# A decoder layer's feed-forward part: first and last tiles' butterfly stages on two engines, the last Hadamard ahead of a down projection, the last y on two engines

**Profiler page.** How to read it: one execution, slowest core, us unless ns; L and a number is a source line. 1 busy time by engine, 2 the same in 40 slices (tenths; PEclk the granted TensorE clock), 3 DMA queues, 4 the chain that set the end, 5 groups by cost and what they waited for, 6 DMA issues and landing times. The chain is left out here.

```text
span 1348.5 us, 14689 instructions
## 1 busy us (share of the span) xinstructions
PE 1180.7 (88%) x5274; PEld 594.1 (44%) x5306; DVE 842.8 (63%) x1059; ACT 648.6 (48%) x1064; POOL 755.8 (56%) x423
## 2 busy tenths in 40 slices
PE   6999897978899999999999999988658888888865
PEld 2443433444444454445444454433225545555443
DVE  1778586865666656666666556752367777677562
ACT  0153445430555555465546555454325564655553
POOL 2010011100699888988888898879425565564561
PEclk9999898997899999999999999988979999999997
DMA  9375263404401113112121211040020000000000
GB/s 345 119 306 179 70 202 96 170 34 121 129 13 32 38 27 98 25 36 48 27 74 25 48 36 37 14 135 1 0 68 1 17 9 16 17 9 17 17 16 16
DMA packets 43927, 90.53 MB, mean 67 GB/s; under 512 B 6424, under 2 KB 22684, under 8 KB 43184
## 3 DMA queue, kind: packets, MB, share of 16 engines
q1 hardware_dynamic: 33840, 53.59, 13.7%
q0 software_dynamic: 6112, 32.27, 6.7%
q10 hardware_dynamic: 3904, 3.74, 0.9%
HBM read 59.15 MB, written 12.47 MB: 53 GB/s over the span
## 5 line engine op out<-in xcount | busy, mean ns | idle before, releaser
L816 POOL TENSOR_TENSOR c_acc<-c_acc,c_probs 128x1024 f32<-128x1024 f32 x186 | 435.6, 2376 | 8.4 <-ACT c_probs L864 7.7
L864 ACT ACTIVATE c_probs<-c_ps_s 128x512 f32<-128x512 f32 x512 | 295.1, 599 | 244.1 <-PE c_ps_s L983 229.0
L1053 DVE TENSOR_REDUCE c_mx<-c_ps_mx 128x1 f32<-128x1024 f32 x256 | 303.9, 1213 | 160.0 <-PE c_ps_mx L972 158.6
L983 PE MATMUL c_ps_s<-c_q,c_k 128*128 128x512 f32 x512 | 273.7, 556 | 24.6 <-ACT c_probs L864 13.9
L310 PE MATMUL a_ps_qkv<-a_w_qkv,a_xT 128*128 128x512 f32 x384 | 175.3, 617 | 13.7 <-DMA a_xT<-in_xT_t 7.6
L972 PE MATMUL c_ps_mx<-c_k,c_q 101*128 101x512 f32 x512 | 172.6, 419 | 5.4 <-DMA c_q<-parts_later 2.8
L983 PEld LDWEIGHTS c_ps_s<-c_q,c_k 128*128 128x128 f32 x512 | 94.9, 191 | 185.8 <-ACT c_probs L864 108.5
L997 PE MATMUL c_ps_pv<-c_probs,parts_later 128*32 128x512 f32 x1024 | 138.1, 612 | 0.9 <-ACT c_probs L864 0.9
L816 POOL TENSOR_TENSOR c_acc<-c_probs 128x1024 f32<-128x1024 f32 x32 | 75.3, 2376 | 111.6 <-PE c_ps_job L938 63.5
L310 PEld LDWEIGHTS a_ps_qkv<-a_w_qkv,a_xT 128*128 128x128 f32 x384 | 75.8, 199 | 109.1 <-issue 93.7
L972 PEld LDWEIGHTS c_ps_mx<-c_k,c_q 101*128 101x128 f32 x512 | 98.4, 197 | 50.6 <-issue 24.1
(11 more groups left out here) (171 smaller groups left out, 1725.2 us busy)
## 6 DMA issues: line engine op xcount, KB each, us to landing
parts_later<-in_w_ffn POOLq DMA_DIRECT2D x32, 768.0 KB, 6.5
c_q<-parts_later SPq DMA_DIRECT2D x188, 64.0 KB, 2.0
ctxT<-in_ctxT SPq DMA_DIRECT2D x4, 2048.0 KB, 9.2
w_quantized<-a_w_ints POOLq DMA_DIRECT2D x18, 384.0 KB, 3.3
c_k<-parts_later SPq DMA_DIRECT2D x48, 128.0 KB
out<-f_res SPq DMA_DIRECT2D x16, 256.0 KB, 2.0
a_w_qkv<-in_w_qkv SPq DMA_DIRECT2D x3, 1024.0 KB, 11.3
a_xT<-in_xT_t SPq DMA_DIRECT2D x12, 256.0 KB, 5.6
```

The source lines that it names most:

```text
L816: nc.gpsimd.tensor_tensor(to, old, pair_tile(n), ALU.add).then_inc(summed, 1)
L864: nc.scalar.activation(exp_tile(n), ps_s[n % 2][:], ACT.Exp).then_inc(exp_done, 1)
L983: nc.tensor.matmul(ps_s[n % 2][:], k[:, g, kt * P:(kt + 1) * P], q[:, g, j, :], start=True, stop=True).then_inc(s_done, 1)
L1053: nc.vector.tensor_reduce(out=mx[:, i % 2, m:m + 1], in_=ps_mx[m % 2][:], axis=AX.X, op=ALU.max).then_inc(mx_taken, 1)
```

**Starting point.**

| | before |
|---|---|
| median of 3 runs | 1349.82 us (1349.17 to 1352.15) |
| profiled execution, its own time | 1350.31 us |
| its span | 1348.5 us |
| mean granted TensorE clock | 0.961 |
| TensorE, weight loads | 1180.7 us (88%), 594.1 us (44%) |
| VectorE, ScalarE, GpSimd | 842.8 us (63%), 648.6 us (48%), 755.8 us (56%) |

**Reference program.**

```python
def act_quant(x):            # per row
    scale = 128 / clip(max(abs(x)), EPS)
    return clip(round(x * scale), -128, 127) / scale

def weight_quant(w):         # ternary
    scale = 1.0 / clip(mean(abs(w)), EPS)
    return clip(round(w * scale), -1, 1) / scale

def bitlinear(x, w):
    return einsum('bsh,oh->bso', act_quant(x), weight_quant(w))

gate = bitlinear(x, w_gate)                    # 512 -> 2048
up = bitlinear(x, w_up)                        # 512 -> 2048
h = silu(gate) * up
y = fwht(h)                                    # Walsh-Hadamard over 2048, / sqrt(2048)
x = layernorm(x + bitlinear(y, w_down))        # 2048 -> 512
```

**Patch.** The last two butterfly stages of tile 0 and of tile 15 are divided: GpSimd keeps the subtractions and VectorE takes the additions. Around tile 0, VectorE's chunks of tile 1's product are placed between those pieces. VectorE's own stages of tile 15 come before tile 13's residual. In the last two turns the order is written out anew: TensorE transposes tile 15's butterfly result (`last_transposes`) after tile 14's Hadamard, applies the Hadamard matrix to it (`last_blocks`) as soon as tile 14's y has been rounded out of PSUM, and then does the two down projections (`late_down`) one after the other. The first half of y of tiles 14 and 15 is rounded and clipped by ScalarE (`first_half`), the second by VectorE (`second_half`). Tile 15's y transposes go to the banks of gate and up.

```diff
@@ -1190,6 +1190,8 @@
         stats_ready = sem("stats_ready")
         moments_ready = sem("moments_ready")
         rstd_step = sem("rstd_step")
+        late_rounded = [sem(f"late_rounded{n}") for n in range(2)]
+        late_under = [sem(f"late_under{n}") for n in range(2)]
         res_ready = sem("res_ready")
         stored = [sem(f"stored{n}") for n in range(2)]
         step = sem("step")
@@ -1207,16 +1209,32 @@
             has_x = j + 3 < TILES
             return {"mixed": n, "x": 4, "y": 4 + has_x + n, "down": 6 + has_x}[kind]
 
+        def late(j, kind, n):
+
+            return {"mixed": 4 * j + n, "y": 8 + 2 * j + n}[kind]
+
         def job_at(j, kind, n=0):
-
+            if j >= TILES - 2:
+                i = j - (TILES - 2)
+                return job_at(TILES - 3, "down") + 1 + (10 + 3 * i if kind == "down" else late(i, kind, n) + (i if kind == "y" else 0))
             return FILL + 8 * j - without_x(j) + place(j, kind, n)
 
         def taken_at(j, kind, n=0):
-
+            if j >= TILES - 2:
+                return taken_at(TILES - 3, "y", 1) + 1 + late(j - (TILES - 2), kind, n)
             return FILL + 7 * j - without_x(j) + place(j, kind, n)
 
-        def bank(kind, n=0):
+        def bank(kind, n=0, j=0):
+            if j == TILES - 1 and kind == "y":
+                return (ps_g, ps_u)[n]
+            if j == TILES - 1 and kind == "down":
+                return ps_job[0]
             return ps_job[BANK[kind][n]]
+
+        def mix_views(s, p):
+            w = P << (2 + s)
+            pair = (h[:, p, :], mix_b[:]) if s == 0 else (mix_b[:], mixed[:, p, :])
+            return tuple(v.rearrange("p (n two h) -> p n two h", two=2, h=w) for v in pair)
 
         @block.sync
         def _(sp):
@@ -1236,6 +1254,15 @@
 
         @block.gpsimd
         def _(pool):
+            def subtractions(j, p):
+
+                pool.wait_ge(mix_v, 4 * j + 4)
+                for s in range(2):
+                    if s:
+                        pool.wait_ge(mix_p, 4 * j + 2)
+                    src, dst = mix_views(s, p)
+                    nc.gpsimd.tensor_tensor(dst[:, :, 1], src[:, :, 0], src[:, :, 1], ALU.subtract).then_inc(mix_p, 1)
+
             def stages(j, p):
 
                 pool.wait_ge(mix_v, 4 * j + 4)
@@ -1264,14 +1291,18 @@
 
             def turn(j):
                 p = j % 2
-                if j + 1 < TILES:
+                if j + 1 < TILES - 1:
                     stages(j + 1, 1 - p)
                 rstds(j, p)
 
             pool.wait_ge(small_set, 4)
-            stages(0, 0)
-            for j in range(TILES):
+            subtractions(0, 0)
+            for j in range(TILES - 2):
                 turn(j)
+            pool.wait_ge(job_done, job_at(TILES - 3, "mixed", 3) + 1)
+            subtractions(TILES - 1, 1)
+            for j in range(TILES - 2, TILES):
+                rstds(j, j % 2)
 
         @block.scalar
         def _(act):
@@ -1336,13 +1367,40 @@
                     clip_y(j, n)
                 take_y(j)
 
+            def first_half(j):
+                p = j % 2
+                act.wait_ge(scale_ready, j + 1)
+                if j == TILES - 2:
+                    act.wait_ge(y_under_ready, 2 * j)
+                else:
+                    act.wait_ge(late_under[0], j - (TILES - 2))
+                nc.scalar.activation(y_rounded[:, 0:I // 2], ps_y[:, 0:I // 2], ACT.Identity, bias=magic[:, 0:1],
+                                     scale=y_scale[:, p:p + 1]).then_inc(late_rounded[0], 1)
+                act.wait_ge(late_rounded[0], j - (TILES - 2) + 1)
+                act.wait_ge(job_done, job_at(j - 1, "y", 1) + 1)
+                nc.scalar.activation(y_under[:, 0:I // 2], y_rounded[:, 0:I // 2], ACT.Relu, bias=top[:, 0:1],
+                                     scale=-1.0).then_inc(late_under[0], 1)
+
+            def take_late_y(j):
+                for n in range(2):
+                    act.wait_ge(job_done, job_at(j, "y", n) + 1)
+                    if n == 0:
+                        act.wait_ge(job_done, job_at(j - 1, "down") + 1)
+                    nc.scalar.activation(yqT[:, n * I // 2:(n + 1) * I // 2], bank("y", n, j)[:].bitcast(BF16), ACT.Copy,
+                                         bias=127.0, scale=1.0 if n else -1.0).then_inc(job_taken, 1)
+
             act.wait_ge(small_set, 4)
             for j in range(2):
                 take_x(j, j, j)
                 silus(j, j)
             take_x(2, 0, 2)
-            for j in range(TILES):
+            for j in range(TILES - 2):
                 turn(j)
+            take_mixed(TILES - 2)
+            take_mixed(TILES - 1)
+            for j in range(TILES - 2, TILES):
+                first_half(j)
+                take_late_y(j)
 
         @block.tensor
         def _(pe):
@@ -1407,7 +1465,7 @@
 
             def blocks(j, n):
                 pe.wait_ge(job_taken, taken_at(j, "mixed", n) + 1)
-                if n == 0 and (j):
+                if n == 0 and 0 < j < TILES - 1:
                     pe.wait_ge(y_rounded_ready, 2 * j)
                 for k in range(4):
                     m = 4 * n + k
@@ -1433,6 +1491,43 @@
                                          start=m == 0, stop=m == MI - 1)
                 i.then_inc(job_done, 1)
 
+            def last_transposes():
+                j = TILES - 1
+                pe.wait_ge(mix_p, 4 * j + 4)
+                for n in range(4):
+                    pe.wait_ge(job_taken, taken_at(j, "mixed", n) - 1)
+                    for k in range(4):
+                        m = 4 * n + k
+                        i = nc.tensor.transpose(bank("mixed", n)[:, k * P:(k + 1) * P],
+                                                mixed[:, j % 2, m * P:(m + 1) * P], ident[:])
+                    i.then_inc(job_done, 1)
+
+            def last_blocks():
+                for n in range(2):
+                    pe.wait_ge(late_rounded[n], 1)
+                for n in range(4):
+                    blocks(TILES - 1, n)
+
+            def late_down(j):
+                for n in range(2):
+                    pe.wait_ge(late_under[n], j - (TILES - 2) + 1)
+                    if j == TILES - 1:
+                        pe.wait_ge((silu_done, h_ready)[n], CH * TILES)
+                    else:
+                        pe.wait_ge(job_taken, taken_at(TILES - 1, "mixed", 3 - n) + 1)
+                    for k in range(MI // 2):
+                        m = MI // 2 * n + k
+                        i = nc.tensor.transpose(bank("y", n, j)[:].bitcast(BF16)[:, k * P:(k + 1) * P],
+                                                y_under[:, m * P:(m + 1) * P], ident_b[:])
+                    i.then_inc(job_done, 1)
+                pe.wait_ge(job_taken, taken_at(j, "y", 0) + 1)
+                for m in range(MI):
+                    if m == MI // 2:
+                        pe.wait_ge(job_taken, taken_at(j, "y", 1) + 1)
+                    i = nc.tensor.matmul(bank("down", 0, j)[:], yqT[:, m * P:(m + 1) * P], w_down[:, m, :],
+                                         start=m == 0, stop=m == MI - 1)
+                i.then_inc(job_done, 1)
+
             def turn(j):
                 p = j % 2
                 hadamard(j, p)
@@ -1447,8 +1542,13 @@
                 transpose_x(j, j)
                 project(j, j, j)
             transpose_x(2, 0)
-            for j in range(TILES):
+            for j in range(TILES - 2):
                 turn(j)
+            hadamard(TILES - 2, 0)
+            last_transposes()
+            last_blocks()
+            late_down(TILES - 2)
+            late_down(TILES - 1)
 
         @block.vector
         def _(dve):
@@ -1496,15 +1596,22 @@
 
                     link(nc.vector.tensor_scalar(h_scale[:, p:p + 1], x_step[:, p:p + 1], up_scale[:, 0:1], None, ALU.mult))
 
-            def stages(j, p):
-
-                for s in range(2):
+            def stages(j, p, part=range(2)):
+
+                for s in part:
                     w = P << s
                     src, dst = (h[:, p, :], mix_a[:]) if s == 0 else (mix_a[:], h[:, p, :])
                     src, dst = (v.rearrange("p (n two h) -> p n two h", two=2, h=w) for v in (src, dst))
                     nc.vector.tensor_tensor(dst[:, :, 0], src[:, :, 0], src[:, :, 1], ALU.add).then_inc(mix_v, 1)
                     nc.vector.tensor_tensor(dst[:, :, 1], src[:, :, 0], src[:, :, 1], ALU.subtract).then_inc(mix_v, 1)
                     dve.wait_ge(mix_v, 4 * j + 2 * s + 2)
+
+            def addition(j, p, s):
+                dve.wait_ge(mix_p, 4 * j + 2 * s)
+                if j >= 2:
+                    dve.wait_ge(job_done, job_at(j - 2, "mixed", 3) + 1)
+                src, dst = mix_views(s, p)
+                nc.vector.tensor_tensor(dst[:, :, 0], src[:, :, 0], src[:, :, 1], ALU.add).then_inc(mix_p, 1)
 
             def largest(j, p):
                 dve.wait_ge(had_done, 4 * j + 4)
@@ -1523,7 +1630,7 @@
```

(41 more changed lines are left out.)

**After the run.** New time over old: 0.9929, so faster.

| | before | after |
|---|---|---|
| median (5 runs each) | 1350.44 us (1349.17 to 1352.85) | 1341.05 us (1338.59 to 1344.71) |
| ratio, 95% interval | | 0.9929 (0.9909 to 0.9949) |
| profiled execution, its span | 1350.31 us, 1348.5 us | 1340.28 us, 1338.5 us |
| feed-forward begins | 978.56 us | 981.18 us |
| feed-forward time, first to last VectorE instruction | 367.5 us | 354.8 us |

The kernel became 0.7% faster, and the interval leaves out 1. The two traces place the change: the tail shrinks by 11.0 us, the start by 1.3 us, the steady turns stay as they were, and the attention parts, whose code is the same, ended 2.6 us later in the trace after. The other 0.4 us of the 12.7 that the feed-forward part gained lie ahead of tile 0's finished h (14.3 and 14.0 us), where the code is the same.

What follows compares the result with a forecast made beforehand. The prediction took both ends of the feed-forward part as serial chains, with the steady turns between them keeping their order. 1349.8 less 1.3 at the start and 10.4 at the end gave 1338.1 us, between 1334.5 and 1341.5.

Steps and rivals of the forecast that it cites:

- The steady turns carry a shift of the start to the end: Between both ends of feed-forward: turns of 20.68 us each keep their order, so a shift at the start arrives whole.
- VectorE and GpSimd take turns: Divided butterflies: additions and subtractions mostly alternate, 7.1 us in place of 9.6; without mutual holdup, the start gains over 3 more.
- The start: First tiles of feed-forward: tile 1's butterflies start about 1.7 us earlier, TensorE's idling may take some back; 1.3 us counted.
- The end: Tiles 14 and 15, from tile 15's butterflies to its down projection: ends at 1332.4, not 1342.85, 10.4 us earlier.
- The 0.9 us set down for a low clock: Tile 15's 16 Hadamard blocks: 4.0 us and about 0.9 more for the low clock.
- The last down projection: Tile 15, end of the tail: 3.5 us at the full clock, in place of 5.2.
- The strongest way to end slower: Both ends: engines hold up VectorE chains, tile 14's maximum 4.2 us late, low clock cancels overlap; about 1354 us; slower 0.03.

**Why the prediction was right, and where its terms were off.**

The forecast was 1338.1 us, 11.7 less than before: 10.4 us at the end of the feed-forward part, 1.3 at its start. The median is 1341.05 us, 9.4 less than the 1350.44 of the runs before, and lies 0.45 us inside the upper bound of 1341.5.

The main cause of the gain is the tail of the feed-forward part. From the maximum of tile 13 to the residual of tile 15 the kernel took 55.8 us before and 44.8 after; with the first tile's part undone it took 44.6, and the runs were still faster by 0.55% (0.33 to 0.77). No single part of the tail makes this. Put in one after the other, the new order of TensorE's work brought 2.6 us (to 53.2), the butterflies divided between VectorE and GpSimd 2.5 (to 50.7), and the rounding and clipping of y divided between ScalarE and VectorE 6.1 (to 44.6). Each of these is a difference of two single traces, and a tail of unchanged code differed by 1.7 us between two; the 6.1 stands clear of that, the other two don't by much.

The clock is part of it. Before, TensorE stood still for 7.1 and 6.7 us ahead of the transposes of the last two tiles' y, and multiplied in the down projections behind them at a granted clock of 0.64 and 0.65 on average (timeline of the kernel before from tile 13's maximum on, then its two stretches).

```profile
1287.11 2.29 DVE L1512 TENSOR_REDUCE f_y_max<-f_ps_y 128x1 f32<-128x2048 f32 x1
...
1314.46 2.07 PE L1423 MATMUL f_ps_job<-f_ident_b,f_y_under 128*128 128x128 bf16 x16 [7.08 <-ACT f_y_under L1314]
...
1317.08 5.24 PE L1432 MATMUL f_ps_job<-f_w_down,f_yqT 128*128 128x512 bf16 x15 [0.55 <-ACT f_yqT L1322]
...
1335.01 2.07 PE L1423 MATMUL f_ps_job<-f_ident_b,f_y_under 128*128 128x128 bf16 x16 [6.70 <-ACT f_y_under L1314]
```

```profile
1317.08:1322.30 5.22, 5.22 (x17) 2.09 (x17) 0.00 (x0) 0.51 (x1) 0.19 (x1) 0.64 0.01 3
1337.60:1342.80 5.20, 5.17 (x15) 1.81 (x14) 0.00 (x0) 0.54 (x1) 0.00 (x0) 0.65 0.00 0
```

With filler matmuls in these waits, whose results nobody reads, the old kernel's tail fell to 51.4 us: the low clock cost it 4.4 us. The new order alone still had such waits in it and lost the same 4.4 us (48.8 with fillers, 53.2 without), so its own overlap is worth 2.6 us with fillers and without; in whole runs it could not be told from the kernel before, at a ratio of 0.9995 (0.9977 to 1.0013). The division of y shortened the wait ahead of the Hadamard blocks from 2.9 to 1.8 us and that ahead of the last transposes from 1.5 to 0.6, and the clock was 1.00 from the blocks to the end. Both traces with y divided have this, neither of the two with the new order, y on ScalarE alone and no fillers; that the shorter waits are what kept the clock up is argued from these four and from the fillers, which brought the same matmuls to 3.81 and 3.63 us without dividing y. The Trainium skill says, in "TensorE: Matmul & The Clock Gate" under "What's actually happening", that "the default state is throttled, and activity releases the throttle"; the traces agree, with the same 16 matmuls at 3.63 us in a busy stretch and at 5.2 after a wait.

Point by point:

- The steady turns carry a shift of the start to the end: so it was, 268.9 us from tile 0's maximum to tile 13's in both traces, and between 268.8 and 269.0 in all eight.
- VectorE and GpSimd take turns: shown. An addition alone takes 1.2 us and was recorded with 2.93 beside a subtraction of 2.34; where VectorE was first, the subtraction was recorded with 3.38. The Trainium skill has this in "SBUF — State Buffer" under "Who interferes with whom": a VectorE instruction with two SBUF inputs contends with a GpSimd instruction that reads SBUF, and the later one blocks. The traces agree, also in that a product with one input in PSUM kept its 0.69 us.
- The start was to bring 1.7 us at tile 1's butterflies, of which TensorE's idling would take back 0.4, so 1.3 at the end. In the two traces it was 2.2, less 0.9, so 1.3: both terms were too small by 0.5, and that the result agrees is luck. TensorE gave back more because, after a wait of 4.1 us, it worked on the first half of tile 0's Hadamard at a granted clock of 0.50, where the kernel before had 1.00 (stretches of the kernel after and of the one before, in this order).

```profile
1010.00:1014.90 4.90, 4.00 (x19) 3.55 (x20) 4.59 (x11) 1.76 (x3) 0.00 (x0) 0.50 0.00 0
```

```profile
1011.00:1018.00 7.00, 6.71 (x56) 6.04 (x58) 6.72 (x11) 2.83 (x5) 0.00 (x0) 1.00 0.01 2
```

- The end was to bring 10.4 us and brought 11.0. Butterflies, halves of y, maximum, scales and down projection took what the rows of before gave. The 0.9 us set down for a low clock in tile 15's Hadamard blocks fell on its transposes and copies instead: 4.2 us, not 3.4, and the blocks had the full clock. The 0.6 us beyond the sum come from butterflies that ended earlier than counted.
- The last down projection was counted at the full clock, 3.5 us in place of 5.2, and came in as 3.63. That term was right, but the prediction gave no reason for the full clock, and the new order does not bring it: with y on ScalarE alone the same matmuls took 5.23 us, and 5.31 with the butterflies divided.
- The strongest way to end slower, in which the two engines hold up whole chains of VectorE's work, let tile 14's maximum come 4.2 us late. It came 1.3 us late; in the second of the divided stages VectorE was served first, by 0.05 us.
- Feed-forward itself gained 12.7 us by the traces, and the runs gained 9.4 (6.9 to 12.3 by the interval). Between the two profiled executions the difference lies ahead of the feed-forward part, which began 2.6 us later in the trace after. The attention code is the same, and its end varied by 5.6 us over eight traces; whether the change has any hand in it stays open, as no run was made for it.

**What to carry to other kernels.**

In a serial tail, read each wait of TensorE's together with the granted clock of the matmuls behind it, and price the two apart: fillers in the waits show what the clock costs (4.4 us here, in the old order and in the new). A reordering that leaves such waits in the chain leaves that cost where it is, and its overlap may be small (2.6 us of a tail of 55.8). A small cut in a helper's work that shortens the waits can be worth more than its own duration (2.3 us of rounding and clipping taken out, 6.1 gained). Dividing an elementwise stage between VectorE and GpSimd with all inputs in SBUF gave turns here, not parallel work: count the sum of both durations, and put work that reads PSUM between them.

**What the runs showed of the hardware.**

- The clock falls late: while TensorE stood still from 1309.0 to 1312.4 us the granted clock was still 1.00, and the transposes that followed ran at 0.55.
- How long the low clock lasts differs for the same code: behind the same waits the 16 matmuls of a down projection took 5.24 and 5.21 us in one trace and 4.47 and 5.00 in another, so a tail of unchanged code differed by 1.7 us between two executions.
- Shorter transposes could come with slower work behind them: with the divided butterflies and y on ScalarE the transposes took 3.30 us in place of the 3.69 with the new order alone, and the blocks after an equal wait of 2.9 us took 6.10 in place of 5.44. In that wait the granted clock was 0.50 in the first and 1.00 in the second, and in the blocks 0.61 and 0.70.
